# The first mixture-of-experts layer of a decoder megakernel: dense products over all tokens replaced by index lists, gathers and scatters

## The diff under test

The first layer's FFN works with index lists too. The eight experts have 320 slots each; two neighbours make a pair with 640 slots, five blocks of 128 rows, the middle block half of one and half of the other. Routing also keeps the second choice's one-hot (`second`). After the search, `ranks` runs once more for slot numbers, and `index_lists(0)` finds for each slot its token and whether the slot is that token's first or second choice. `to_row` is the row in an HBM array `choices0` of 2 x 1024 rows (empty slots point past its end and are dropped), `from_row` the token's row in `rows0`, an HBM copy of `xn` with the gates beside it. GpSimd gathers blocks into `xgr0` (two buffers of five blocks), TensorE turns them, ScalarE copies them to `xgT0`, each weight slice stands for one product of 320 columns, the result is copied by VectorE, turned back, multiplied by the gate (`eo0`) and scattered by GpSimd. When all are in, SyncE reads both arrays back and VectorE adds them to `x`.

```diff
 # sync
+            sp.dma_start(yd.rearrange(...), rowpad[:, 0:D]...broadcast_to([P, 2 * T, D])).then_inc(S("padded"), 16)
-            for u in range(2):
+            for u in range(4):
                 load_weights(0, u, u)
+            sp.wait_ge(S("f_xn"), T)
+            sp.dma_start(rowd0_t[:, :, 0:D], xn[:, :, :]).then_inc(S("rows_in"), 16)
+            sp.wait_ge(S("probs"), 1)
+            sp.dma_start(rowd0_t[:, :, D:D + 8], rq[:, 0:NP[0]]...).then_inc(S("rows_in"), 16)
+            for u in range(4, 8):
+                sp.wait_ge(S("down0"), 4 * (u - 4) + 4)
+                load_weights(0, u, u % 4)
             for u in range(4):
+                sp.wait_ge(S("down0"), 4 * (u + 4) + 4)
                 load_weights(1, u, u)
+            for p in range(2):
+                sp.wait_ge(S(f"sent{p}"), 2 * 5 * 16)
+            for h in range(2):
+                for c in range(2):
+                    sp.dma_start(ysum[:, c, 4 * h:4 * h + 4, :], yd[...]...).then_inc(S(f"y_in{h}"), 16)
 # gpsimd
+            def experts0():
+                ...
+                for p in range(2):
+                    for k in range(5):
+                        gather(p, k)
+                for p in range(4):
+                    for k in range(5):
+                        scatter(p, k)          # waits eo0 >= 5 * p + k + 1
+                        if p + 2 < 4:
+                            gather(p + 2, k)
             def experts1():
-                pool.wait_ge(S("a_hot"), 1)
-                pool.tensor_tensor(a_tok, a_hot, tile128..., ALU.mult).then_inc(S("a_tok"), 1)
 # tensor
+                def turn_in(p):
+                    pe.wait_ge(S(f"fetched{p % 2}"), (p // 2 + 1) * 5 * 16)
+                    ...
+                    for k in range(5):
+                        mm = pe.transpose(bank[2 + k // 4]..., xgr0[:, 5 * (p % 2) + k, 0:D], ident[:, :])
+                def up(s):      # waits h0 >= s - 1, 320 columns into bank[s % 2]
+                def down(s):    # waits h0 >= s + 1, 320 columns, four slices summed in bank[6 + e % 2]
+                def turn_out(e):    # waits yT0 >= e + 1, two or three transposes into bank[4 + e % 2]
+                turn_in(0)
+                for s in range(32):
+                    if s % 8 == 6 and s // 8 + 1 < 4:
+                        turn_in(s // 8 + 1)
+                    up(s)
+                    if s >= 2:
+                        down(s - 2)
+                    if s >= 6 and s % 4 == 2:
+                        turn_out((s - 6) // 4)
+                down(30)
+                down(31)
+                turn_out(7)
 # scalar
+                for s in range(32):
+                    if s % 8 == 6 and s // 8 + 1 < 4:
+                        turned_in(s // 8 + 1, 0)
+                        turned_in(s // 8 + 1, 1)
+                    ...
+                    act.activation(hh[:, s % 4, 0:CAP[0]], bank[s % 2][:, 0:CAP[0]], ACT.Relu).then_inc(S("h0"), 1)
 # vector, index_lists(0)
+                    one_hots(small[0], lo, 16).then_inc(S("small"), 1)
+                    one_hots(large[0], hi, 24).then_inc(S("large"), 1)
+                    chain(dve.scalar_tensor_tensor(out=ev(tile_of, 0), in0=ev(second, 0), scalar=float(TOK), in1=tile128...))
+                    for g in range(2):
+                        ins = dve.tensor_tensor(b_num[:, :, g, 1], small[0]..., ev(tile_of, 0)..., ALU.mult)
+                    ...             # 16 products on TensorE, own0, tok_ab0, spread0, two products
+                    chain(dve.tensor_scalar(empty[:, :], bank[4][:, 0:20], 0.0, float(1 << 20), ALU.is_equal, ALU.mult))
+                    chain(dve.scalar_tensor_tensor(out=to_row[:, :], in0=bank[4][:, 0:20], scalar=-1.0, in1=empty[:, :], ...))
+                    dve.tensor_scalar(from_row[:, :], to_row[:, :], TOK - 1, None, ALU.bitwise_and).then_inc(S("idx"), 1)
 # vector, experts0: per pair, after both copies of 128x320 to yT0, six products of a block by its gates into eo0
+            def add_choices():
+                for h in range(2):
+                    dve.wait_ge(S(f"y_in{h}"), 32)
+                    for c in range(2):
+                        chain(dve.tensor_tensor(x[:, 4 * h:4 * h + 4, :], ysum[:, c, 4 * h:4 * h + 4, :], x[:, 4 * h:4 * h + 4, :], ALU.add))
```

More of the change, by code:

```diff
@@ L502, in _ @@
                     rsqrt(2 * layer + 1)
+                if layer == 0:
+                    experts0()
                 if layer == 1:
@@ L778, in search @@
                 ranks(tied, n, e).then_inc(S("tie_ranks"), 1)
-                if layer == 1:
-                    pe.wait_ge(S("taken"), 1)
-                    ranks(taken, n, e).then_inc(S("slot_ranks"), 1)
-                    return
-                pe.wait_ge(S("gates"), 1)
-                pe.transpose(bank[5][0:n, 0:P], gtok[:, 0:n], ident[:, :]).then_inc(S("gates_T"), 1)
+                pe.wait_ge(S("taken"), layer + 1)
+                ranks(taken, n, e).then_inc(S("slot_ranks"), 1)
             def open_sums():
@@ L852, in experts0 @@
-                with pe.Fori(0, 4) as i:
-                    unit(i, 0)
-                    unit(i, 1)
+                pe.wait_ge(S("large"), 1)
+                pe.wait_ge(S("b_p"), 1)
+                pe.wait_ge(S("num_t"), 1)
+                for g in range(2):
+                    for t in range(T):
+                        mm = pe.matmul(bank[5][0:96, g * P:(g + 1) * P], large[0][:, t, 4 * g:4 * g + 4, :].rearrange("p e c -> p (e c)"),
+                                       b_num[:, t, g].rearrange("p k e c -> p (k e c)"), start=(t == 0), stop=(t == T - 1))
@@ new lines, in experts0 @@
+                mm.then_inc(S("tok_mm"), 1)
+                pe.wait_ge(S("spread"), 1)
+                for g in range(2):
+                    mm = pe.matmul(bank[4][:, 10 * g:10 * g + 10], spread0[:, g].rearrange("p a c -> p (a c)"), of_block[:, :],
+                                   start=True, stop=True)
+                mm.then_inc(S("idx_mm"), 1)
+                def turn_in(p):
+                    pe.wait_ge(S(f"fetched{p % 2}"), (p // 2 + 1) * 5 * 16)
+                    if p:
+                        pe.wait_ge(S("x0_Tc"), 2 * p)
+                    for k in range(5):
+                        mm = pe.transpose(bank[2 + k // 4][:, (k % 4) * P:(k % 4 + 1) * P], xgr0[:, 5 * (p % 2) + k, 0:D], ident[:, :])
+                        if k >= 3:
+                            mm.then_inc(S("x0_T"), 1)
@@ new lines, in down @@
+                def down(s):
+                    e, m = divmod(s, 4)
+                    pe.wait_ge(S("h0"), s + 1)
+                    if m == 0 and e >= 2:
+                        pe.wait_ge(S("yT0"), e - 1)
+                    pe.matmul(bank[6 + e % 2][:, 0:CAP[0]], wring[:, e % 4, 512 + m * P:512 + (m + 1) * P], hh[:, s % 4, 0:CAP[0]],
+                              start=(m == 0), stop=(m == 3)).then_inc(S("down0"), 1)
+                def turn_out(e):
+                    pe.wait_ge(S("yT0"), e + 1)
+                    p, blocks = e // 2, ((0, 1), (2, 3, 4))[e % 2]
+                    if p:
+                        pe.wait_ge(S("eo0"), 5 * (p - 1) + blocks[-1] + 1)
+                    for i, k in enumerate(blocks):
+                        mm = pe.transpose(bank[4 + e % 2][:, i * P:(i + 1) * P], yT0[:, k * P:(k + 1) * P], ident[:, :])
+                    mm.then_inc(S("y0_T"), 1)
@@ L1525, in route @@
                 dve.wait_ge(S("router"), layer + 1)
-                z = bank[5 if layer in (1, 2) else 2][:, 0:n].rearrange("p (t e) -> p t e", t=T)
+                z = bank[5 if layer < 3 else 2][:, 0:n].rearrange("p (t e) -> p t e", t=T)
                 if layer == 3:
@@ L1544, in route @@
                         chain(dve.scalar_tensor_tensor(out=r2[:, 0:n], in0=r1[:, 0:n], scalar=-4.0, in1=rp[:, 0:n], op0=ALU.mult, op1=ALU.add))
-                        onehot_of_max(layer, ev(r2, layer), ev(rq, layer))
-                        chain(dve.tensor_tensor(r1[:, 0:n], r1[:, 0:n], rq[:, 0:n], ALU.add))
+                        best2 = ev(second if layer == 0 else rq, layer)
+                        onehot_of_max(layer, ev(r2, layer), best2)
+                        chain(dve.tensor_tensor(ev(r1, layer), ev(r1, layer), best2, ALU.add))
@@ L1762, in _ @@
                         dve.sem_inc(S("banks_free"), 1)
+                    if layer == 0:
+                        add_choices()
         return
```

310 lines of the change are left out of this document (182 added, 128 removed).

## The computation

```python
probs = softmax(xf @ Wr)                       # (1024, 8)
topk_probs, topk_experts = top_k(probs, 2)
for e in range(8):
    gate = sum(where(topk_experts == e, topk_probs, 0))
    vals, idx = top_k(where(any(topk_experts == e), gate, -inf), 320)
    g = where(isfinite(vals), vals, 0)
    y = y.at[idx].add(g[:, None] * (relu(xf[idx] @ W1[e]) @ W2[e]))
x = x + y
```

## Baseline

| | us |
|---|---|
| median of 3 runs | 836.44 |
| the three runs | 830.51, 836.44, 847.59 |
| profiled execution, its own time | 840.18 |
| its span, first to last instruction | 838.2 |
| PE busy | 584.9 (70%) |
| DVE, ACT, POOL busy | 287.7, 208.7, 145.5 |
| mean granted TensorE clock | 0.808 of 2.4 GHz |

### One profiled run, no edit

One profiled execution on the slowest core, in us unless ns is written; L12 is line 12 of the kernel. 1 busy time (PEld: TensorE's weight loads), 2 busy tenths in 40 slices (PEclk: granted clock), 3 DMA queues, 4 the chain that ended last, 5 costly groups with the idle time before them and its releaser, 6 DMA issues.

```text
span 838.2 us, 7744 instructions
## 1 busy us (share of the span) xinstructions
PE 584.9 (70%) x2461; PEld 342.3 (41%) x2461; DVE 287.7 (34%) x730; ACT 208.7 (25%) x411; POOL 145.5 (17%) x152
## 2 busy tenths in 40 slices
PE   2788532899996587964277775385899777853585
PEld 1356421344443255642234443242433354542364
DVE  3465453100012233335632221245444306643021
ACT  1323100233333132311012332220211243320242
POOL 7200100000002200000033554100000262223132
PEclk9987655899999587766579998565799899975598
DMA  7300001132313000000004672000000301001300
GB/s 252 102 1 0 1 0 26 41 86 76 74 50 151 1 0 1 0 26 3 0 15 130 199 209 52 25 1 0 1 28 29 133 20 61 0 1 38 112 17 8
DMA packets 30322, 41.26 MB, mean 49 GB/s; under 512 B 5377, under 2 KB 25029, under 8 KB 30162
## 3 DMA queue, kind: packets, MB, share of 16 engines
q1 hardware_dynamic: 26610, 37.03, 13.9%
q0 software_dynamic: 3680, 3.82, 2.5%
HBM read 35.06 MB, written 6.24 MB: 49 GB/s over the span
## 4 chain that ended last, share of the span: by engine, by line
PE 54%; DVE 15%; POOL 10%; issue 8%; DMA 7%; ACT 6%; POOLq 0%; DVEq 0%; ACTq 0%
PE bank L835 7%; PE bank L841 7%; PE bank L610 6%; PE bank L639 3%; DMA xgr<-rows,idx 3%; DMA residual<-eo,idx 2%; PE bank L624 2%; PE bank L866 2%; DVE ind L1621 2%; PE bank L870 2%; POOL pr L494 2%; PE bank L756 2%; PE bank L719 2%; PE bank L772 2%; PE bank L862 2%
## 5 line engine op out<-in xcount | busy, mean ns | idle before, releaser
L835 PE MATMUL bank<-lg,wbig 128*128 128x512 f32 x128 | 65.1, 613 | 10.7 <-DVE lg L1652 10.7
L1223 ACT ACTIVATE PT<-bank 128x512 f32<-128x512 f32 x64 | 38.2, 597 | 111.4 <-PE bank L835 111.4
L841 PE MATMUL bank<-PT,wbig 128*128 128x512 f32 x128 | 62.8, 592 | 0.0
L1065 ACT ACTIVATE PT<-bank 128x512 f32<-128x512 f32 x64 | 36.1, 596 | 101.0 <-PE bank L624 81.0
L428 POOL TENSOR_TENSOR rstd<-ve,neghalf 128x8 f32<-128x8 f32 x8 | 13.2, 1647 | 228.7 <-DVE ve L1332 228.4
L1652 DVE TENSOR_TENSOR lg<-xnT,gb 128x1024 f32<-128x1024 f32 x8 | 9.8, 1226 | 96.7 <-DMA gb<-gates 96.7
L610 PE MATMUL bank<-A,xaT 128*128 128x512 f32 (+1 forms) x64 | 37.7, 718 | 7.5 <-ACT xaT L1065 7.5
L835 PEld LDWEIGHTS bank<-lg,wbig 128*128 128x128 f32 x128 | 25.1, 197 | 42.8 <-issue 42.8
L772 PE MATMUL bank<-ind,ones_bf 128*128 128x56 bf16 (+1 forms) x160 | 13.7, 250 | 38.5 <-DVE ind L1621 38.5
L624 PE MATMUL bank<-ident,pr 128*128 128x128 f32 x192 | 30.2, 309 | 10.0 <-POOL pr L494 7.4
L841 PEld LDWEIGHTS bank<-PT,wbig 128*128 128x128 f32 x128 | 24.5, 191 | 30.9 <-issue 30.9
(11 more groups left out here) (310 smaller groups left out, 1089.9 us busy)
## 6 DMA issues: line engine op xcount, KB each, us to landing
wbig<-in_fw SPq DMA_DIRECT2D x16, 768.0 KB, 5.2
wbig<-in_fw SPq DMA_DIRECT2D x8, 544.0 KB, 5.4
wbig<-in_fw SPq DMA_DIRECT2D x8, 512.0 KB, 3.4
gb<-gates SPq DMA_DIRECT2D x8, 512.0 KB, 8.8
wbig<-in_aw SPq DMA_DIRECT2D x1, 2048.0 KB, 9.4
sorted_rows<-rowpad SPq DMA_DIRECT2D x1, 1950.0 KB, 15.6
Vb<-sorted_rows SPq DMA_DIRECT2D x3, 650.0 KB, 5.8
wbig<-in_fw SPq DMA_DIRECT2D x8, 192.0 KB, 2.3
```

The lines of the kernel that those rows point to most:

```text
L835: pe.matmul(bank[s % 4][:, :], wring[:, j, m * P:(m + 1) * P], xg[:, j, n * 512:(n + 1) * 512], start=True, stop=True).then_inc(S("gu0"), 1)
L841: mm = pe.matmul(bank[6 + n][:, :], wring[:, j, 512 + m * P:512 + (m + 1) * P], hh[:, s % 4, :], start=False, stop=False, skip_group_check ...
L1065: return act.activation(dst, src, ACT.Copy)
L1223: act.activation(hh[:, s % 4, :], bank[s % 4][:, :], ACT.Relu).then_inc(S("h0"), 1)
```

## On the chip

Faster: a run takes 3.9% less time than it did.

The changed kernel is faster. Its median is 805.45 us over four runs; the kernel before, run beside it on the same chip, has 840.41 (830.51 to 847.59). The ratio is 0.961, with an interval from 0.955 to 0.967. The forecast of 797 lies 8 us under it and the time is inside the range. The profiled execution took 802.6 with a span of 800.9, against 840.18 and 838.2 before.

The account below looks back on a forecast made before the run. TensorE bounds the old stage, GpSimd's round of transfers the new one. Gain 38.3 us at the second layer's first tile + 1.7 at its list - 0.2 setup = 39.8: 840.18 to 800.4 profiled, median 797; range 782 to 822.

Parts of the forecast that it names:

- the round of transfers: First layer's experts: alternating GpSimd scatters and gathers, landing, TensorE's restart and end of a pair; 21.55 us a round.
- the seam: From reading the arrays back to the second layer's first tile: loads from 226.0, additions end 233.3, tile 239.6 us.
- rival 1: GpSimd's scatters: each pays the 0.9 us start after its wait, not 0.3; 10 us more, 807; chance 0.18.
- rival 2: Gathers land in 4.9 us instead of 2.6 because weights move then too; 806; chance 0.12.
- rival 3: TensorE loses nothing to half clock after its waits; 3 x 2.5 us less, 789; chance 0.09.
- rivals 4 and 5: GpSimd's transfers: VectorE's lock holds each, +21 us, 818, chance 0.06; or they do not overlap, 865, chance 0.05.
- the product: TensorE's expert products: 256 of 512 columns become 64 of 320, 0.27 us each, 17 us in all.
- Half clock: TensorE restarts at 1.2 GHz instead of 2.4 after waiting for gathers; 2.5 us each time.
- Landing: An indirect gather's data arrives 2.6 us after the gather starts on GpSimd.
- The additions: VectorE adds the choices read back to `x`; the last two additions take 1.42 us.
- the products' cover of 2.4 us: GpSimd's second-layer products, moved behind the scatters, end at 235.5, before VectorE's statistics at 237.9.
- The second list: Second layer's index list: a shorter product chain moves `own` from 424.89 by 1.7 us.

Follow-up runs that it names:

- e3_half_columns: Changed kernel with up and down products of 160 columns instead of 320; total 796.6 us, first gather to loads 76.3 us for 86.7.
- a2_after_again: The changed kernel run once more without an edit; 814.0 us in a single run.
- e1_adds_alone: Changed kernel with GpSimd's eight second-layer masked products started only after VectorE's four additions; total 812.2 us.
- the two repeated runs: The changed kernel run twice more without an edit: 814.0 us in one, 815.0 us in the other's profiled execution, ratio 0.959.
- e2_finish_pair: Changed kernel with TensorE finishing a pair's products and transposes out before turning in the next pair; total 801.3 us, ratio 0.957.
- e4_all_gathers: Changed kernel with all 20 gathers issued first, into a 20-block buffer, and the 20 scatters after; total 796.5 us, ratio 0.951.
- e5_all_three: e4_all_gathers plus second-layer masked products and value bias on VectorE while idle, and each pair's first two blocks gated early; median 784.6 us, ratio 0.942.
- e7_split_gathers: e5_all_three with GpSimd pausing after ten gathers, and again before the scatters; total 800.9 us, ratio 0.952.
- e8_split_act: e7_split_gathers with the second layer's masked products made by ScalarE instead of VectorE; median 796.0 us, ratio 0.938.
- e9_best: e5_all_three with the second layer's masked products made by ScalarE instead of VectorE; median 785.1 us, ratio 0.930.

## Looking back

### Why the prediction was right, and where it was not

The mechanism stood: the stage is bound by the round of transfers, the path runs through the last gathers of pairs 0, 2 and 3 (the fifth, fifteenth and twentieth), TensorE's restart and the first scatter behind each, and the seam comes through the additions. None of the rivals happened. GpSimd did not pay 0.9 us after each scatter's wait (0.30 from one transfer to the next, rival 1); the gathers landed after 3.0 us (rival 2 had 4.9); TensorE did lose to half clock (rival 3); transfers stayed 1.30 us apart (rivals 4 and 5). Step by step:

| step | forecast, us | measured, us |
|---|---|---|
| first gather starts | 149.7 | 149.56 |
| to TensorE's turn in of pair 0 | 7.9 | 8.3 |
| to scatter(0,0) | 11.55 | 16.64 |
| first round, to scatter(1,0) | 21.55 | 22.96 |
| second round, to scatter(2,0) | 21.55 | 23.33 |
| to the loads | 13.75 | 15.44 |
| to the end of the additions | 7.3 | 9.57 |
| to the second layer's first tile | 6.3 | 5.99 |

The differences add up to the 12.2 us by which the first tile is late. The index list ahead of the first gather came out as worked, step by step (`own` at 145.42 for 145.6, the last index at 148.63 for 148.8).

- **The term that failed is the product.** I wrote "256 products of 512 columns become 64 of 320, 0.27 us each". The 258 in the earlier trace rows are records, as are the six in the earlier trace rows, and a product in fp32 leaves two; the same row shows it, for it has 64 operations of ScalarE, one for each up product of 512 columns. So there were 64 up and 64 down products, 128 at 0.86 us, not 128 and 128, as the description of the kernel before also has it. A product of 320 is 0.54. That makes 18 x 0.27 = 4.9 us in the first step, 8 x 0.27 = 2.15 in each round, and it makes the fourth pair's results late (1.86 us at 228.86), which I had ready in time. e3_half_columns puts the price back to 0.27 and the front becomes the forecast's.
- **Half clock** was priced at 2.5 us each time. In the changed kernel's first profile it cost 3.0 us at the start (five transposes and between four and five products at double time), 1.4 in the round at 189.26 and 1.9 in that at 212.05. In a2_after_again the restart at 190.44 stayed at 1.07 us a product until 196, some 3.0 us, and the rounds took 24.6 and 24.2 us. So 2.5 lies between what the runs show, and in the first profile part of the product's error was hidden by it.
- **Landing** took 3.0 us at the gathers that count, for 2.6; **issue** of the nine transfers 11.74, for 11.6.
- **The additions** were priced from a row in which one input comes from PSUM and GpSimd is idle. Here both inputs are in SBUF and GpSimd's products, moved behind the scatters by the same change, run beside them. I had seen that the products move there and asked only whether they end in time, not what they meet. Cost 1.9 us on the path (e1_adds_alone), and the products' cover of 2.4 us was still enough: the root at 250.10 waited for the statistics, not for them.
- **The second list** moved `own` by 1.75 us, for 1.7.
- **The sum**: 28 us of the gain are shown to be the change's (26.1 at the first tile, 1.75 at the list), for 39.8. The first profile showed 37.3, close to the forecast by luck: some 9 us of it came in later stages that I had not priced, 6.6 of them where the granted clock was 0.74 for 0.60, and the two repeated runs keep some 2 us of it, without a shown cause.

### What to carry to other kernels

Before a duration from a row is multiplied by a count, check what one record is: compare the count with that of an engine that handles each result once. Where an edit moves work to another place in an engine's queue, look also at what runs beside it there: here VectorE's additions went from 0.69 to 1.45 us each and GpSimd's eight products from 8.88 to 10.20 while both worked on SBUF operands. And compare two profiles stage by stage, from one fixed event to the next: a total that fits can hold a mis-sized stage and a clock that happened to be granted.

### What the runs showed of the hardware that was not expected

- An fp32 product takes two records and, at full clock, 0.54 us for 320 columns and 0.86 for 512; per column that is four cycles of 2.4 GHz (0.54 us x 2400 / 320).
- ScalarE stood 3 to 7.4 us (e2_finish_pair, e4_all_gathers, e5_all_three, e7_split_gathers, e8_split_act, e9_best) on a signal whose sender had finished by the trace, and in four of these runs waits of VectorE ended in the same way (e5_all_three, e7_split_gathers, e8_split_act, e9_best). Each such wait of ScalarE began while GpSimd issued indirect transfers without idle time beside TensorE's products; in e5_all_three and e9_best it lasted 3.3 and 3.2 us beyond the last issue. Neither the place in the program nor the length of the burst explains it; the cause is open.
- After a wait of 11.7 us TensorE went back to the faster pace after 3 us of work in one execution of the changed kernel (189.26 to 192) and after 6 in another (a2_after_again, 190.44 to 196.7).
- A scatter's issue on GpSimd grew from 0.98 to 1.50 us under VectorE's products of two SBUF inputs, and did not grow under its operations that read PSUM.
